# State scan with chunks outside and states inside, and both gathered results added on VectorE

**Profiler page.** How to read it: one execution, slowest core, us unless ns; L and a number is a source line. 1 busy time by engine, 2 the same in 40 slices (tenths; PEclk the granted TensorE clock), 3 DMA queues, 4 the chain that set the end, 5 groups by cost and what they waited for, 6 DMA issues and landing times. The chain is left out here.

```text
span 477.5 us, 8965 instructions
## 1 busy us (share of the span) xinstructions
PE 380.8 (80%) x2247; PEld 269.6 (56%) x2248; DVE 294.0 (62%) x835; ACT 253.4 (53%) x597; POOL 250.6 (52%) x249
## 2 busy tenths in 40 slices
PE   2989659999990499598888888887999399999930
PEld 2746659999990233132222222266468299899930
DVE  6768114444441777989999999988581134344413
ACT  5453326655560668756676666757442065466510
POOL 3478715545543202667777777730777334455534
PEclk9989969999996599879999999997699799999985
DMA  7612724687734000000000000000114636767617
GB/s 231 202 52 74 241 56 118 186 222 200 197 117 157 22 0 0 0 1 1 0 0 0 0 0 0 0 1 2 50 58 130 199 87 189 198 180 203 190 35 234
DMA packets 38909, 45.76 MB, mean 96 GB/s; under 512 B 6194, under 2 KB 23368, under 8 KB 38880
## 3 DMA queue, kind: packets, MB, share of 16 engines
q1 hardware_dynamic: 34192, 36.94, 28.3%
q0 software_dynamic: 4544, 8.47, 5.0%
q10 hardware_dynamic: 144, 0.00, 0.0%
HBM read 34.82 MB, written 11.49 MB: 97 GB/s over the span
## 5 line engine op out<-in xcount | busy, mean ns | idle before, releaser
L604 ACT ACTIVATE place<-bank,place 128x128 f32<-128x128 f32 x312 | 89.2, 369 | 92.6 <-PE bank L1152 92.6
L456 POOL DMA_INDIRECT back<-slot_y,slot_x x78 | 76.7, 984 | 93.9 <-DVE slot_y L899 79.1
L495 POOL TENSOR_TENSOR place<-place 128x512 f32<-128x512 f32 x64 | 81.3, 1270 | 32.4 <-DVE place L1023 32.2
L445 POOL DMA_INDIRECT slots<-rows,slot x64 | 67.3, 1052 | 48.4 <-DVE rows L827 30.2
L1152 PE MATMUL bank<-place 128*128 128x128 f32 x624 | 85.7, 283 | 0.0
L1167 PE MATMUL bank<-wproj,place 128*128 x624 | 83.4, 277 | 1.8 <-issue 0.9
L1023 DVE TENSOR_TENSOR_SCAN place<-bank,place 128x512 f32<-128x512 f32 x64 | 80.6, 1260 | 0.1
L1152 PEld LDWEIGHTS bank<-place 128*128 128x128 f32 x624 | 78.9, 199 | 0.5 <-DVE place L887 0.4
L1167 PEld LDWEIGHTS bank<-wproj,place 128*128 128x128 f32 x624 | 75.8, 192 | 3.2 <-issue 3.0
L1273 PE MATMUL bank<-place,ident 128*128 128x512 f32 x128 | 67.8, 611 | 1.6 <-POOL place L495 1.6
L702 ACT ACTIVATE bank<-back_sb,a_neg 128x512 f32<-128x512 f32 x64 | 44.3, 692 | 35.9 <-DVE place L1023 35.9
(11 more groups left out here) (147 smaller groups left out, 456.6 us busy)
## 6 DMA issues: line engine op xcount, KB each, us to landing
place<-in_L_ffn_Wfc_b_dram SPq DMA_DIRECT2D x78, 258.0 KB, 3.3
slot_x<-slots SPq DMA_DIRECT2D x78, 65.0 KB, 2.9
back_sb<-back SPq DMA_DIRECT2D x8, 512.0 KB, 6.1
back<-slot_y,slot_x POOLq DMA_INDIRECT x78, 3.3
slots<-pad_rows SPq DMA_DIRECT2D x16, 65.0 KB, 2.0
xres<-_attn_hidden_states_dram SPq DMA_DIRECT2D x4, 256.0 KB, 3.9
slots<-rows,slot POOLq DMA_INDIRECT x64, 2.6
out_dram<-xres SPq DMA_DIRECT2D x4, 256.0 KB, 2.4
```

The lines of the kernel that those rows point to most:

```text
L445: pool.indirect_dma_start(out=slots_dram[:, :], out_offset=bass.IndirectOffsetOnAxis(ap=slot[:, k, t:t + 1], axis=0), in_=rows[:, k, t, :] ...
L456: pool.indirect_dma_start(out=back_dram[:, :], out_offset=bass.IndirectOffsetOnAxis(ap=slot_x[:, r, ID:ID + 1].bitcast(I32), axis=0), in_= ...
L495: pool.tensor_tensor(seen[:, c, :], state[:, c, :], c_sb[:, c, :], ALU.mult).then_inc(seen_ok, 1)
L604: ins = nc.scalar.activation(slot_h[:, r % NEAR, h, :], bank[FC_BANK[r % NEAR]][:, h * P:(h + 1) * P], ACT.Gelu_apprx_tanh, bias=slot_w[:, ...
```

**Starting point.**

| | us |
|---|---|
| median of 3 runs (480.19 to 480.42) | 480.2 |
| the profiled execution's own time | 479.26 |
| its span in the profile | 477.5 |
| VectorE (DVE) busy | 294.0 (62%) |
| TensorE (PE) busy | 380.8 (80%) |
| ScalarE (ACT) busy | 253.4 (53%) |
| GpSimd (POOL) busy | 250.6 (52%) |

**Computes.**

```python
dA = jnp.exp(jnp.einsum('bdl,dn->lbdn', delta, A))
dBu = jnp.einsum('bdl,bnl,bdl->lbdn', delta, Bm, u)
def step(h, inp):
    dA_t, dBu_t, C_t = inp
    h = dA_t * h + dBu_t
    return (h, jnp.einsum('bdn,bn->bd', h, C_t))
_, ys = jax.lax.scan(step, h0, (dA, dBu, Ct))
y = jnp.transpose(ys, (1, 2, 0)) + u * Dp[None, :, None]
...
x = x + 0.5 * ffn(layernorm(x))
x = x + mamba(layernorm(x))
x = x + 0.5 * ffn(layernorm(x))
```

**Patch.** The scan runs over chunks outside and states inside, without a hardware loop. Each of the 16 states has a row of SBUF, in which a chunk's last value starts the next chunk. B, C, the decay and the sums have two banks each; the copies of C and the products have four buffers. The skip term of a chunk is added in the fourth step of the next chunk. VectorE adds both gathered results to the residual, and GpSimd's addition goes.

```diff
+        state = view(STATES, CH)
+        c_sb = view(4, CH)
+        seen = view(4, CH)
+        drive = view(2, CH)
...
-        def scan_steps(eng, step):
-            for n in range(2):
-                for c in range(NCH):
-                    step(n, c)
-            with eng.Fori(2, STATES - 1) as n:
-                for c in range(NCH):
-                    step(n, c)
+        B_BANK, C_BANK, SUM_BANK, DECAY_BANK = (0, 1), (2, 3), (4, 5), (6, 7)
+        def scan_steps(step):
             for c in range(NCH):
-                step(STATES - 1, c)
+                for n in range(STATES):
+                    step(c, n, c * STATES + n)
...
-            def pair(ph):
-                for q in range(NCH):
-                    pool.wait_ge(back_in[q], 16 * (ph + 1))
-                    both = back[:, :, q * TPC:(q + 1) * TPC, :]
-                    pool.tensor_tensor(both[:, 0], both[:, 0], both[:, 1], ALU.add).then_inc(paired, 1)
...
             def add_back(ph, q):
-                dve.wait_ge(paired, NCH * ph + q + 1)
+                dve.wait_ge(back_in[q], 16 * (ph + 1))
                 if q == 0:
                     dve.wait_ge(ys_added, NCH * (ph + 1))
                 xq = xres[:, chunk(q), :]
+                nc.vector.tensor_tensor(xq, xq, back[:, 1, chunk(q), :], ALU.add).then_inc(paired, 1)
+                dve.wait_ge(paired, NCH * ph + q + 1)
                 nc.vector.tensor_tensor(xq, xq, back[:, 0, chunk(q), :], ALU.add).then_inc(back_added, 1)
...
+                def with_skip(c):
+                    dve.wait_ge(summed, (c + 1) * STATES)
+                    nc.vector.scalar_tensor_tensor(y[:, c * CH:(c + 1) * CH], u[:, c * CH:(c + 1) * CH], vec[:, SKIP:SKIP + 1],
+                                                   bank[SUM_BANK[c % 2]][:, :], ALU.mult, ALU.add).then_inc(y_ok, 1)
...
+                def scan(c, n, s):
+                    if s + 1 < STEPS:
+                        drives(s + 1)
                     dve.wait_ge(driven, s + 1)
                     dve.wait_ge(decay_ok, s + 1)
...
+                    nc.vector.tensor_tensor_scan(state[:, n, :], bank[DECAY_BANK[s % 2]][:, :], drive[:, s % 2, :],
+                                                 state[:, n, CH - 1:CH] if c else 0.0, ALU.mult, ALU.add).then_inc(scanned, 1)
+                    if c and n == 3:
+                        with_skip(c - 1)
...
+                def broadcast(s):
+                    c, n = s // STATES, s % STATES
                     cs = slice(c * CH, (c + 1) * CH)
+                    if s >= 2:
+                        pe.wait_ge(driven, s - 1)
+                    nc.tensor.matmul(bank[B_BANK[s % 2]][:, :], pick[:, n, :], parts[:, cs],
+                                     start=True, stop=True).then_inc(b_ps, 1)
...
+                def sums(c, n, s):
+                    if s + 2 < STEPS:
+                        broadcast(s + 2)
+                    if s >= 2:
+                        add_state(s - 2)
```

More of the change, by code:

```diff
@@ L140, in macaron @@
         plan = sb("plan", [1, 2, MAX_TILES], I32)
-        place = sb("place", [P, 5 * NCH * CH])
+        place = sb("place", [P, (STATES + 10) * CH])
         taken = [0]
@@ L151, in view @@
             taken[0] += size
-            assert taken[0] <= 5 * NCH * CH
+            assert taken[0] <= (STATES + 10) * CH
             if len(shape) == 2:
@@ L163, in macaron @@
         taken[0] = 0
-        sp_abs = view(NCH, CH)
[L166 to L172, removed]
+        state = view(STATES, CH)
+        c_sb = view(4, CH)
+        seen = view(4, CH)
+        drive = view(2, CH)
+        taken[0] = 0
+        sp_abs = view(NCH, CH)
+        sp_exp = view(NCH, CH)
+        sp_ln = view(NCH, CH)
+        sp_one = view(NCH, CH)
+        sp_err = view(NCH, CH)
         back = sb("back_sb", [P, TOPK, TILES, D])
@@ L484, in mamba, with read_out @@
                     pool.tensor_tensor(du[:, cs], delta[:, cs], u[:, cs], ALU.mult).then_inc(du_pool, 1)
[L487 to L490, removed]
+                def read_out(c, n, s):
                     pool.wait_ge(scanned, s + 1)
                     pool.wait_ge(c_copied, s + 1)
[L493 to L497, removed]
+                    if s >= 4:
+                        pool.wait_ge(summed, s - 3)
+                    pool.tensor_tensor(seen[:, s % 4, :], state[:, n, :], c_sb[:, s % 4, :], ALU.mult).then_inc(seen_ok, 1)
+                scan_steps(read_out)
             ffn(0)
-            pair(0)
             mamba()
             ffn(1)
-            pair(1)
         @block.scalar
@@ L690, in mamba, with decays @@
                 copy_z(3)
-                act.wait_ge(z_conv, NCH)
                 act.wait_ge(a_neg_ok, 1)
-                def decays(n, c):
-                    s = n * NCH + c
-                    if known(n) and n == 0:
-                        act.wait_ge(delta_ok, c + 1)
[L698 to L703, removed]
+                def decays(c, n, s):
+                    if s >= 2:
+                        act.wait_ge(scanned, s - 1)
+                    else:
+                        act.wait_ge(max_ok, NCH)
+                    if n == 0:
+                        act.wait_ge(delta_ok, c + 1)
+                    nc.scalar.activation(bank[DECAY_BANK[s % 2]][:, :], delta[:, c * CH:(c + 1) * CH], ACT.Exp,
+                                         scale=a_neg[:, n:n + 1]).then_inc(decay_ok, 1)
                     act.wait_ge(c_ps, s + 1)
[L705 to L709, removed]
+                    if s >= 4:
+                        act.wait_ge(seen_ok, s - 3)
+                    nc.scalar.activation(c_sb[:, s % 4, :], bank[C_BANK[s % 2]][:, :], ACT.Copy).then_inc(c_copied, 1)
+                scan_steps(decays)
                 for c in range(NCH):
@@ L999, in mamba, with drives @@
                     max_err(c)
-                def drives(n, c):
-                    s = n * NCH + c
-                    if known(n) and n == 0:
+                def drives(s):
+                    c = s // STATES
+                    if s % STATES == 0:
                         dve.wait_ge(du_pool if c else du_ok, max(c, 1))
-                    else:
-                        dve.wait_ge(scanned, s - NCH + 1)
+                    if s >= 2:
+                        dve.wait_ge(scanned, s - 1)
@@ L1007, in drives @@
                     dve.wait_ge(b_ps, s + 1)
-                    nc.vector.tensor_tensor(drive[:, c, :], du[:, c * CH:(c + 1) * CH], bank[0][:, :],
+                    nc.vector.tensor_tensor(drive[:, s % 2, :], du[:, c * CH:(c + 1) * CH], bank[B_BANK[s % 2]][:, :],
                                             ALU.mult).then_inc(driven, 1)
[L1011 to L1016, removed]
+                def with_skip(c):
+                    dve.wait_ge(summed, (c + 1) * STATES)
+                    nc.vector.scalar_tensor_tensor(y[:, c * CH:(c + 1) * CH], u[:, c * CH:(c + 1) * CH], vec[:, SKIP:SKIP + 1],
+                                                   bank[SUM_BANK[c % 2]][:, :], ALU.mult, ALU.add).then_inc(y_ok, 1)
@@ L1017, in scan @@
+                def scan(c, n, s):
+                    if s + 1 < STEPS:
+                        drives(s + 1)
                     dve.wait_ge(driven, s + 1)
                     dve.wait_ge(decay_ok, s + 1)
-                    if not known(n) or n:
-                        dve.wait_ge(seen_ok, s - NCH + 1)
                     if c:
-                        dve.wait_ge(scanned, s)
-                    nc.vector.tensor_tensor_scan(state[:, c, :], decay[c % 2][:, :], drive[:, c, :],
-                                                 state[:, c - 1, CH - 1:CH] if c else 0.0, ALU.mult, ALU.add).then_inc(scanned, 1)
+                        dve.wait_ge(seen_ok, s - STATES + 1)
+                        dve.wait_ge(scanned, s - STATES + 1)
+                    nc.vector.tensor_tensor_scan(state[:, n, :], bank[DECAY_BANK[s % 2]][:, :], drive[:, s % 2, :],
+                                                 state[:, n, CH - 1:CH] if c else 0.0, ALU.mult, ALU.add).then_inc(scanned, 1)
+                    if c and n == 3:
+                        with_skip(c - 1)
@@ L1029, in mamba @@
                 ln_sum(2)
-                drives(0, 0)
+                drives(0)
                 ln_sum(3)
[L1032 to L1037, removed]
+                dve.wait_ge(exp_ok, NCH)
+                dve.wait_ge(delta_ok, NCH)
+                scan_steps(scan)
+                with_skip(NCH - 1)
             ffn(0)
@@ L1241, in mamba @@
                         conv_z(c, k)
-                def broadcast(n, c):
-                    s = n * NCH + c
+                def broadcast(s):
+                    c, n = s // STATES, s % STATES
                     cs = slice(c * CH, (c + 1) * CH)
[L1247 to L1261, removed]
+                    if s >= 2:
+                        pe.wait_ge(driven, s - 1)
+                    nc.tensor.matmul(bank[B_BANK[s % 2]][:, :], pick[:, n, :], parts[:, cs],
```

(28 more changed lines are left out.)

**Estimate beforehand.** The prediction took VectorE to bound the scan. Skip-term additions +2.0, B's banks -1.3, the end -1.3 and the first phase +0.5 summed to -0.1 us, giving 480.0 us, between 478.2 and 481.8.

**Effect.** Run time went up by 1.7%.

The changed kernel takes 487.31 us (median of 4 runs, 486.52 to 488.9) against 480.19 us (479.47 to 480.42): 1.0168 times the time before, with a 95% interval of 1.0139 to 1.0197; the two medians alone give 1.0148, inside that interval. It is slower by 7.1 us. The profiled execution took 486.52 us, with a span of 484.8 us against 477.5.

The account below looks back on a forecast made before the run.

Parts of the forecast that it names:

- no change that matters: Whole kernel: terms sum to -0.1 us, 480.0 us; chances 0.33 for faster, 0.40 for the same, 0.27 for slower.
- VectorE is the limit in the scan: State scan, 200 to 312 us: 63 scans and 63 products fill the stretch, VectorE idle only 1.3 us.
- The step that failed: State scan: same 64 scans and 64 products, so loop swap and unrolling buy nothing; only skip-term additions are added.
- deeper buffers for C and for GpSimd's products: State scan: they serve ScalarE and GpSimd, which wait for VectorE anyhow; no time was put on them.
- overlap slightly: State scan: VectorE's recorded durations, 121.0 us in the stretch from 200 to 312 us, overlap slightly.
- The additions of the skip term inside the scan: State scan: three additions now stand inside the stretch VectorE fills and push later scans, plus 2.0 us.
- Behind the last scan: Scan's end: three additions, 2.04 us together, ran there while VectorE had to wait for GpSimd and TensorE; the fourth stays.
- Two banks for B: State scan: should take away VectorE's 1.3 us of waiting for TensorE's broadcast of B, minus 1.3 us.
- strongest way to a slower kernel: Scan and first phase: TensorE still delivers B late and first-phase additions save no contention, giving 482.3 us.
- The end: Last phase's additions: GpSimd's sum goes, six VectorE additions of 0.70 us end near 473.2, not 474.59: minus 1.3 us.
- The first phase: First feed-forward phase: four VectorE additions of 0.68 us come in, GpSimd's first and one contention go: plus 0.5 us.

**Why the prediction was wrong.**

The main cause of the slower kernel is that the change gave the product of du and B two buffers instead of four, so that each product waits for the scan that VectorE runs just ahead of it. With four buffers, and the wait put back to a scan two steps older, all else of the change kept, the kernel took 479.31 us, the same as before (ratio 0.9973 to 1.0021); with four buffers and the wait for the scan just ahead kept it took 487.33 us, as the changed kernel with 487.31. The scan's step, one product and one scan, rose from 1.758 to 1.902 us, 8.9 us in 62 steps. The kernel as a whole lost less, 7.1 us: in the two traces the last additions took 0.9 us less, and the stages ahead of all that was changed happened to be 1.1 us shorter.

The prediction was "no change that matters", 480.0 us between 478.2 and 481.8. Point by point:

- That VectorE is the limit in the scan held. Its scans and products follow one another without a gap before the change, but for two late broadcasts, and that is why 0.144 us per step reaches the end of the scan in full.
- The step that failed is the one that put what is added to VectorE's work in the scan at the additions of the skip term alone, because both orders run the same 64 scans and 64 products of the same shape. The wait of each product for the scan just ahead of it was put at nothing, without a reason; it measured 8.9 us. What the step says of the loops and the unrolled code holds: with four buffers the step is 1.758 us in either kernel. But the sum counted instructions and didn't look at what each of them waits for. The changed kernel has `drive = view(2, CH)`, and product s waits for s-1 scans where it waited for s-NCH+1.
- The prediction named deeper buffers for C and for GpSimd's products. Of these only C's bank was doubled: the copies of C and GpSimd's products have four buffers in both kernels. The product of du and B went from four buffers to two, and the prediction doesn't mention it. It also said that the recorded durations "overlap slightly", 121.0 us in a stretch of 112, and didn't ask what lets them overlap.
- What lets them overlap is that the next instruction need not wait for the one ahead. Without such a wait the product starts 0.08 us before the recorded end of the scan; with it, 0.03 us after. The product then takes 0.69 instead of 0.66 us, and the scan starts 0.03 us later behind it: 0.14 us a step. That holds for two kernels that differ in the wait alone. The Trainium skill, in "Perfetto Trace Analysis", section "DVE / Act Engine Instruction (TENSOR_ADD, Activation, etc)", says that the recorded end is when the memory has acknowledged the writes and the semaphore is pushed, and that the next instruction may begin to read earlier, when the last one has finished executing. The 0.08 us of overlap and its loss behind a wait agree with it. The Trainium skill, in "VectorE: DVE Perf Modes", section "The DRAIN you can't avoid", says that copies with a semaphore after each took as long as copies with one after the last. That is about raising a semaphore, which every product and every scan does in all kernels of this case, so that no run here tests it. Waiting for the instruction just ahead was not free: two kernels that differ in that wait alone are 8.0 us apart.
- The additions of the skip term inside the scan, plus 2.0 us in the prediction, cost 0.53 us each in the changed kernel, 1.6 us, and 0.64 us each once the wait is gone, 1.9 us. The sign was right and the size nearly so. Behind the last scan nothing was gained, as foreseen: before, VectorE spent 2.04 us on three of them and then waited 0.62 us for TensorE; after, it waits 2.62 us.
- Two banks for B, minus 1.3 us: VectorE's two waits for the broadcast are gone, and two steps of 2.53 and 2.56 us are of common length again, some 1.5 us. Right. So the prediction's strongest way to a slower kernel, B still late and no contention saved in the first phase, did not come about; its 482.3 us, which lay outside the stated range, is 5 us short of the measured time too.
- The end, minus 1.3 us (1.4 by the prediction's own times): the last additions took 6.34 instead of 7.26 us from the first quarter's arrival, minus 0.92. The additions shrank to 0.69 us as foreseen, but the second quarter arrived 2.03 us after the first and not 1.67. In the trace of the changed kernel with four buffers it arrived 2.85 us after, and only 0.09 us of the gain was left (7.17 us). The prediction took the arrivals of one run as fixed.
- The first phase, plus 0.5 us: VectorE's part grew by 0.6 us (from 12.15 to 12.76 us), of which 0.15 us reached the first scan. The sign was right; most of it found slack in the stages behind.

Apart from the missed wait the sum was near: with the wait undone the kernel takes 479.31 us, where the kernel before took 478.9 us beside it. In part its terms made up for each other: the late broadcasts gave back a little more and the additions of the skip term cost a little less than foreseen, while the end gave back less.

**What to carry to other kernels.**

Where one engine is the limit and its instructions follow without a gap, look through the diff for waits of that engine on itself: a ring of buffers (the buffers that an instruction writes in turn) should be deep enough that none of its instructions waits for the one issued just ahead. Here the product is issued one scan early, so two buffers make it wait for its neighbour, and four do not. When the recorded durations add up to more than the stretch holds, the overlap is part of the speed, and a wait between neighbours takes it away while busy shares and waits in the profile barely move: here VectorE was busy for 99% of the scan before and for 98% after.

**What the runs showed of the hardware.**

- A wait on VectorE for its own instruction just ahead cost 0.144 us per step of 1.76 us, though the profile names only 0.04 us of idle time before each product. The rest is lost overlap and a product recorded as 0.69 instead of 0.66 us.
- In the hardware loop the same wait cost more: steps of 2.00 us against 1.91 us in unrolled code of the same kernel. Why is open: the loop's register instructions are a guess that no run tests. Without the wait, the steps of the looped and of the unrolled kernel are alike, 1.758 us.
- The second of four DMA transfers issued 0.6 us apart arrived 1.67, 1.83, 2.03, 2.85 and 2.87 us after the first in five traces. In the three traces of kernels that add both results on VectorE, the last additions took 6.34, 7.17 and 7.19 us with it.
